# Feed-forward stage of a retention layer: weight loads in parts, features two units ahead, biases and gating on VectorE

**Profiler page.** One profiled execution on the slowest core, in us unless ns is written; L12 is line 12 of the kernel. 1 busy time (PEld: TensorE's weight loads), 2 busy tenths in 40 slices (PEclk: granted clock), 3 DMA queues, 4 the chain that ended last, 5 costly groups with the idle time before them and its releaser, 6 DMA issues.

```text
span 1290.1 us, 19230 instructions; the slowest of 8 cores (1284.7 to 1290.1 us)
## 1 busy us (share of the span) xinstructions
PE 1018.9 (79%) x7034; PEld 623.2 (48%) x7034; DVE 393.9 (31%) x849; ACT 324.4 (25%) x698; POOL 231.0 (18%) x242
## 2 busy tenths in 40 slices
PE   0179989698951699999996603999999999999991
PEld 0024433465631456656553102766666666766660
DVE  0577600235632359568455300010101010010101
ACT  0012222113320243353344201222212222222210
POOL 1000000002310234144145200011303031111203
PEclk9999999599976799999997656999999999999996
DMA  9432202399999710110000197001112020202111
GB/s 145 138 120 109 98 1 39 76 147 117 123 118 115 117 67 1 67 50 18 34 18 17 49 309 277 1 34 66 50 50 99 1 98 1 99 28 72 49 50 49
DMA packets 15853, 100.54 MB, mean 78 GB/s; under 512 B 3092, under 2 KB 3476, under 8 KB 11796
## 3 DMA queue, kind: packets, MB, share of 16 engines
q0 software_dynamic: 3952, 35.93, 18.5%
q1 hardware_dynamic: 11668, 55.01, 12.4%
q10 hardware_dynamic: 144, 8.39, 1.9%
HBM read 110.08 MB, written 33.55 MB: 111 GB/s over the span
## 4 chain that ended last, share of the span: by engine, by line
PE 60%; DVE 14%; another core or an unknown queue 7%; DMA 7%; issue 6%; POOL 2%; ACT 2%; DVEq 1%; SPq 0%; ACTq 0%; POOLq 0%
PE pX L786 59%; DMA xg<-xseg 4%; DMA xg<-xpre 2%; POOL xg L408 2%; DVE bnst L453 2%; DVE bnst L454 1%; DVE Pm L477 1%; DVE xg L647 1%; DVE xg L644 1%; ACT xg L782 1%; PE pX L801 1%; ACT hT L775 1%; DVE mvc L457 1%; DVE xg L528 1%
## 5 line engine op out<-in xcount | busy, mean ns | idle before, releaser
L786 PE MATMUL pX<-xnT,WB 128*128 128x256 bf16 x3584 | 425.9, 279 | 69.6 <-issue 54.0
L786 PEld LDWEIGHTS pX<-xnT,WB 128*128 128x128 bf16 x3584 | 349.6, 100 | 135.9 <-issue 83.5
L786 PE MATMUL pX<-WB,hT 128*128 128x512 bf16 (+1 forms) x1088 | 242.3, 374 | 39.1 <-ACT WB L679 39.1
L786 PEld LDWEIGHTS pX<-WB,hT 128*128 128x128 bf16 x1088 | 106.7, 98 | 160.6 <-issue 40.7
L786 PE MATMUL pX<-WB 128*128 128x512 bf16 (+3 forms) x896 | 153.9, 327 | 35.9 <-DVE Pm L477 31.4
L644 DVE SCALAR_TENSOR_TENSOR xg<-pX,xg 128x1024 f32<-128x1024 f32 x16 | 19.6, 1224 | 505.9 <-ACT xg L782 464.0
L775 ACT ACTIVATE hT<-pX,b1Ts 128x256 bf16<-128x256 f32 x256 | 99.5, 479 | 207.7 <-PE pX L786 207.7
L786 PEld LDWEIGHTS pX<-WB 128*128 128x128 bf16 (+2 forms) x896 | 67.6, 105 | 118.9 <-issue 60.4
L408 POOL TENSOR_TENSOR xg<-sld,xg 128x1024 f32<-128x1024 f32 x16 | 37.4, 2337 | 454.9 <-DVE xg L647 401.7
L477 DVE TENSOR_TENSOR Pm<-pX,maskS 128x384 bf16<-128x384 f32 x128 | 65.0, 549 | 83.5 <-PE pX L786 83.4
L786 PE MATMUL pX<-WB,xg 128*128 128x512 bf16 x256 | 66.1, 397 | 13.1 <-POOL xg L400 12.5
(11 more groups left out here) (99 smaller groups left out, 750.8 us busy)
## 6 DMA issues: line engine op xcount, KB each, us to landing
xg<-xpre SPq DMA_DIRECT2D x12, 1024.0 KB, 5.9
xg<-xseg SPq DMA_DIRECT2D x8, 1024.0 KB, 5.9
w1b<-w POOLq DMA_DIRECT2D x1, 8192.0 KB, 109.8
w2b<-w POOLq DMA_DIRECT2D x1, 8192.0 KB, 186.8
s_scr<-WB SPq DMA_DIRECT2D x16, 512.0 KB, 2.9
xg<-xseg SPq DMA_DIRECT2D x16, 512.0 KB, 4.7
sld<-s_scr SPq DMA_DIRECT2D x16, 512.0 KB, 3.3
out<-sld POOLq DMA_DIRECT2D x16, 512.0 KB, 3.0
```

Source lines behind the costliest of these rows:

```text
L786: return t.matmul(o, lhsT, rhs, start=start, stop=stop, skip_group_check=True, **kw)
```

**Timings so far.**

| | before |
|---|---|
| time, median of 3 runs | 1357.72 us (1292.75 to 1392.39) |
| the profiled execution | 1291.87 us, span 1290.1 us |
| span of the eight cores | 1284.7 to 1290.1 us |
| PE busy over the span | 1018.9 us (79%) |
| DVE, ACT, POOL busy | 393.9, 324.4, 231.0 us |
| granted TensorE clock, mean of the slowest core | 0.914 |
| chain that ended last, by engine | PE 60%, DVE 14%, DMA or unknown queue 14%, issue 6% |

**Computes.**

```python
x = L0_attn_x                                   # (2, 8192, 1024) f32
xn = _layernorm(x, axis=-1)
# s: 16 heads of 64, Q = xn@Wq+bq, K, V alike
#    scores = Q K^T / 8 * decay mask (0.99**(i-j), causal); retained = scores @ V
#    normed = layernorm(retained)*gamma + beta; G = sigmoid(xn@Wg+bg)
#    s = (normed * G) @ Wo + bo
s = _L0_attn_ref(xn, ...)
h = jax.nn.gelu(jnp.einsum('bse,eh->bsh', xn, w1) + b1, approximate=False)   # 1024 -> 4096
g = _silu(jnp.einsum('bsh,he->bse', h, w2) + b2)                             # 4096 -> 1024
return x + s * g
```

**Modification.** w1 is stored feature tile by feature tile, and each quarter of it loads as soon as the projection weights in its place have been used for the last group (K, V, Q, then G); w2 loads in six parts, each behind the last reader of its place. The first 16 feature banks (a bank is two tiles of 128 features by 256 tokens) are made in the tail of the last group, around its sums and its output projection; from then on unit u of outputs is followed by the features of unit u + 2, with two buffers for h and the three PSUM banks of the projections. The bias rows that TensorE multiplied by ones are gone: VectorE adds b_o to s and b_2 to the outputs. The gating moves from GpSimd to VectorE and goes by 512 columns; GpSimd only issues the stores. Core of the diff:

```diff
@@ numbering of the three PSUM banks @@
-    for step in range(-1, NG + 1):
+    for step in range(-1, NG):
...
+    for i in range(8 * NU):
+        if i == 12:
+            for k in range(4):
+                num["W%d" % k, NG - 1] = len(num)
+        num["H", i] = len(num)
@@ places @@
-    def w1S(c0, n):
-        return WB1[:, c0:c0 + n]
+    def w1S(dht, dm):
+        return WB1[:, 1024 * dht + 128 * dm:1024 * dht + 128 * dm + 128]
+    def w2S(dht, c0, n):
+        o = 8192 + 1024 * dht if dht < 24 else 1024 * (dht - 24)
+        return WB2[:, o + c0:o + c0 + n]
+    hU = [small, hT]
+    yb = [xg23[:, 0:512], xg23[:, 512:1024]]
+    th = [xg23[:, 1024:1536], xg23[:, 1536:2048]]
-    pH = [X0, X1]
@@ sync_program @@
-        e.wait_ge(s_w1h, 16)
-        pj_full(e, "G3", NG - 1)
-        e.dma_start(out=w1S(0, 32768), in_=w1b.ap()).then_inc(s_w1, 16)
...
+            if g == NG - 2:
+                e.wait_ge(s_w1h, 16)
+                for j in range(3):
+                    pj_full(e, ("K3", "V3", "Q3")[j], NG - 1)
+                    e.dma_start(out=WB1[:, 8192 * j:8192 * j + 8192],
+                                in_=w1b[:, 8192 * j:8192 * j + 8192]).then_inc(s_w1[j], 16)
+            if g == NG - 1:
+                pj_full(e, "G3", NG - 1)
+                e.dma_start(out=WB1[:, 24576:32768], in_=w1b[:, 24576:32768]).then_inc(s_w1[3], 16)
+                e.wait_ge(s_w2h, 16)
+                e.wait_ge(s_rt, 8 * NG)
+                e.dma_start(out=w2S(0, 0, 8192), in_=w2b[:, 0:8192]).then_inc(s_w2[0], 16)
+                e.dma_start(out=w2S(8, 0, 4096), in_=w2b[:, 8192:12288]).then_inc(s_w2[1], 16)
+                e.wait_ge(s_sd[0], 16 * (NG - 1))
+                e.wait_ge(s_sd[1], 16 * (NG - 1))
+                e.dma_start(out=w2S(12, 0, 4096), in_=w2b[:, 12288:16384]).then_inc(s_w2[2], 16)
+        for i, (dht, n) in enumerate([(20, 4), (24, 8), (16, 4)]):
+            if i == 0:
+                e.wait_ge(s_as, 8 * NG)
+            elif i == 1:
+                pj_full(e, "W3", NG - 1)
+            else:
+                e.wait_ge(s_sd[0], 16 * NG)
+                e.wait_ge(s_sd[1], 16 * NG)
+            e.dma_start(out=w2S(dht, 0, 1024 * n), in_=w2b[:, 1024 * dht:1024 * (dht + n)]).then_inc(s_w2[3 + i], 16)
+        for q in range(4 * NG):
+            n, c = q // 2, 512 * (q % 2)
+            if q >= 4:
+                e.wait_ge(s_od[q % 4], 16 * (q // 4))
+            e.dma_start(out=xg01[:, 512 * (q % 4):512 * (q % 4) + 512],
+                        in_=xseg[:, 512 * q:512 * q + 512]).then_inc(s_fx[q % 4], 16)
+            if q >= 2:
+                e.wait_ge(s_po, q - 1)
+            e.dma_start(out=sld[:, 512 * (q % 2):512 * (q % 2) + 512],
+                        in_=s_scr[128 * n:128 * n + 128, c:c + 512]).then_inc(s_fs[q % 2], 16)
@@ gpsimd_program @@
-            e.tensor_tensor(scrB, sld[:, :], scrA, ALU.mult).then_inc(s_po1, 1)
...
-            e.tensor_tensor(sld[:, :], xb, scrB, ALU.add).then_inc(s_po, 1)
...
+        for q in range(4 * NG):
+            n, c = q // 2, 512 * (q % 2)
+            e.wait_ge(s_po, q + 1)
+            e.dma_start(out=out[128 * n:128 * n + 128, c:c + 512],
+                        in_=xg01[:, 512 * (q % 4):512 * (q % 4) + 512]).then_inc(s_od[q % 4], 16)
@@ vector_program @@
-            v.scalar_tensor_tensor(scrB, y[:, :], 0.5, scrA, ALU.mult, ALU.mult).then_inc(s_dv, 1)
...
-            v.scalar_tensor_tensor(scrA, y[:, :], 0.5, scrB, ALU.mult, ALU.add).then_inc(s_g2, 1)
+        for q in range(4 * NG):
...
+            v.wait_ge(s_fs[q % 2], 16 * (q // 2 + 1))
+            v.tensor_tensor(so, so, boB[:, c:c + 512], ALU.add)
+            v.wait_ge(s_yf, q + 1)
+            v.tensor_tensor(yb[q % 2], y, bvB[:, c:c + 512], ALU.add).then_inc(s_yb, 1)
+            v.wait_ge(s_th, q + 1)
+            v.scalar_tensor_tensor(yb[q % 2], th[q % 2], 1.0, yb[q % 2], ALU.add, ALU.mult).then_inc(s_dv, 1)
...
+            v.scalar_tensor_tensor(so, yb[q % 2], 0.5, so, ALU.mult, ALU.mult).then_inc(s_dv, 1)
...
+            v.wait_ge(s_fx[q % 4], 16 * (q // 4 + 1))
+            v.tensor_tensor(xq, xq, so, ALU.add).then_inc(s_po, 1)
@@ scalar_program @@
+        def gelus(i):
+            p, h = pj_bank("H", i), hU[(i // 8) % 2]
+            pj_full(a, "H", i)
+            for sub in range(2):
+                lt, dht = 2 * (i % 8) + sub, 2 * (i % 16) + sub
+                ins = a.activation(h[:, 256 * lt:256 * lt + 256], p[:, 256 * sub:256 * sub + 256],
+                                   AF.Gelu, bias=b1Ts[:, dht:dht + 1])
+            ins.then_inc(pj_used("H", i), 1)
+        def tanhs(q):
+            a.wait_ge(s_yb, q + 1)
+            a.activation(th[q % 2], yb[q % 2], AF.Tanh, scale=0.5).then_inc(s_th, 1)
+        for i in range(7):
+            gelus(i)
         scaled(NG - 1, 0)
+        gelus(7)
+        gelus(8)
         scaled(NG - 1, 1)
+        for i in range(9, 12):
+            gelus(i)
         for k in range(4):
             s_rows(NG - 1, k)
...
+        for i in range(12, 16):
+            gelus(i)
+        for u in range(NU):
+            if u + 2 < NU:
+                for i in range(8 * u + 16, 8 * u + 24):
+                    gelus(i)
+                    if u % 2 == 1 and i % 2 == 0:
+                        tanhs(2 * (u - 1) + (i % 8) // 2)
@@ tensor_program @@
-            mm(pj_bank(name, g), orbS[0:1, :], boB[0:1, 512 * ns:512 * ns + 512],
-               False, True).then_inc(s_pj[PJ[name, g] % 3], 1)
...
+        def features(i):
+            g = i // 16
+            p = pj_bank("H", i)
+            pj_free("H", i)
+            if g == 0 and i % 4 == 0:
+                t.wait_ge(s_w1[i // 4], 16)
+            for sub in range(2):
+                dht = 2 * (i % 16) + sub
+                for dm in range(NDM):
+                    ins = mm(p[:, 256 * sub:256 * sub + 256], w1S(dht, dm),
+                             xnT[:, 2048 * dm + GRP * g:2048 * dm + GRP * g + GRP], dm == 0, dm == NDM - 1)
+            ins.then_inc(s_pj[PJ["H", i] % 3], 1)
+        def outputs(u):
+            half = u % 2
+            for it in range(2):
+                for ns in range(2):
+                    q = 2 * (u - half) + 2 * it + ns
+                    if half == 0 and q >= 4:
+                        t.wait_ge(s_yb, q - 3)
+                    for lt in range(16):
+                        dht = 16 * half + lt
+                        if u == 0 and it == 0 and ns == 0 and lt in (0, 8, 12):
+                            t.wait_ge(s_w2[{0: 0, 8: 1, 12: 2}[lt]], 16)
+                        if u == 1 and it == 0 and ns == 0 and lt in (0, 4, 8):
+                            t.wait_ge(s_w2[{0: 5, 4: 3, 8: 4}[lt]], 16)
+                        if it == 0 and ns == 0 and lt % 2 == 0:
+                            pj_copied(t, "H", 8 * u + lt // 2)
+                        ins = mm(pY[it][:, 512 * ns:512 * ns + 512],
+                                 hU[u % 2][:, 256 * lt + 128 * it:256 * lt + 128 * it + 128],
+                                 w2S(dht, 512 * ns, 512), lt == 0 and half == 0, lt == 15 and half == 1)
+                    if half == 1:
+                        ins.then_inc(s_yf, 1)
+        features(0)
+        features(1)
         ret_sums(NG - 1)
+        for i in range(2, 12):
+            features(i)
         for k in range(4):
             s_out(NG - 1, k)
...
+        for i in range(12, 16):
+            features(i)
...
+        for u in range(NU):
+            outputs(u)
+            if u + 2 < NU:
+                for i in range(8 * u + 16, 8 * u + 24):
+                    features(i)
```

More of the change, by code:

```diff
@@ L28 @@
 D256 = float(D ** 256)
+NU = 2 * NG
 FILL = ["K0", "Q0", "K1", "Q1", "V0", "K2", "Q2", "K3", "Q3", "V1",
@@ L108, in build_nc @@
     b_k = din("b_k", [1, DM])
-    b_o = din("b_o", [1, DM])
-    b_2 = din("b_2", [1, DM])
+    b_o = din("b_o", [128, DM])
+    b_2 = din("b_2", [128, DM])
     bqT = din("bqT", [128, NDM])
@@ L142, in build_nc @@
     xg23 = SB("xg23", [128, 2048], F32)
[L143 to L147, removed]
+    small = SB("small", [128, 4608], BF16)
     identS = SB("identS", [128, 128], BF16)
@@ L158, in build_nc @@
     bkB = SB("bkB", [1, DM], BF16)
-    boB = SB("boB", [1, DM], BF16)
+    boB = SB("boB", [128, DM], BF16)
     bqTs = SB("bqTs", [128, NDM], F32)
@@ L193, in XH @@
         return WB2[:, 8192 + c0:8192 + c0 + n]
-    def w1S(c0, n):
-        return WB1[:, c0:c0 + n]
-    def w2S(c0, n):
-        return WB2[:, c0:c0 + n]
+    def w1S(dht, dm):
[3 more added lines that the diff above has]
+        return WB2[:, o + c0:o + c0 + n]
     zB = WB2[0:1, 14336:15360]
@@ L217, in build_nc @@
     sqb = [hT[:, 3072:3584].bitcast(F32), hT[:, 3584:4096].bitcast(F32)]
-    b2B = Pm[0:1, 0:1024]
+    Pm = small[:, 0:1536]
+    xnb = [small[:, 1536:2560], small[:, 2560:3584]]
+    state = small[:, 3584:4608].bitcast(F32)
+    hU = [small, hT]
+    yb = [xg23[:, 0:512], xg23[:, 512:1024]]
+    th = [xg23[:, 1024:1536], xg23[:, 1536:2048]]
```

(78 more changed lines are left out.)

**Forecast.** TensorE was taken to bound the feed-forward stage; 752 us to its start, plus 8 x 55.8, less 28.4 of early features, plus 9 of tail gave 1179 us of span. Forecast 1182 us, 8 times in 10 between 1160 and 1250.

**After the run.** Faster: a run takes 9.1% less time than it did.

The time is 1175.32 us in the median (1174.6 to 1236.07), a ratio of 0.9087 to before (95% interval 0.9061 to 0.9113). Two of the executions before (1357.72 and 1392.39 us) and one after (1236.07 us) were disturbed and the ratio leaves them out, so that 1175 us stands against about 1293 us.

The account below looks back on a forecast made before the run.

Parts of the forecast that it names:

- the first term: Weight load ahead of the feed-forward stage: loading in parts takes TensorE's 53.9 us standstill from 742 to 796 off the path.
- Filling the last group's tail: First group's features, 28.4 us, fill the idle and slow stretch ahead of 742 us; that stage then ends at about 752 us.
- The sum: Whole span: 752 + 8 x 55.8 - 28.4 + 9 = 1179 us, about 1181 us of time.
- the 32 bias matmuls of the feed-forward stage: Feed-forward stage: four bias matmuls, 4 x 0.257 us, leave each group.
- The stall of 1.65 us per group: Feed-forward stage: TensorE's idle time of about 1.65 us per group (9.9 us over six groups) goes.
- The tail at the end: From TensorE's last work to the span's end: estimated 9 us, with 512-column chunks on VectorE and no second load wait.
- stay hidden: Feed-forward stage: VectorE's five new passes of some 0.65 us per chunk fit in 14 us per chunk, costing no time.
- The feared drop of the clock: Feed-forward stage: without rests TensorE's clock falls to about 0.8, adding some 105 us to 418; time about 1287 us.
- the eight groups: Feed-forward stage: 55.8 us per group instead of 58.45, less 28.4 us for first features already made.

**Why the prediction was right, and where its terms were off.**

**The main cause.** The weights of the feed-forward stage no longer make TensorE wait. Before, it stood still for 54.0 us ahead of the first features. With the loads in parts put into the kernel before, with their places in the queue and in memory and nothing else, the time fell from 1291.6 to 1236.2 us, 55 us of the 118 us gained. The prediction named this as the first term and gave it its size, the idle stretch of 53.9 us, and that held.

**What in the load mattered.** It was not only that it came in one piece. The w1 load left at 743.3 us because it stood behind two stores in its queue; issued ahead of them, still whole, it brought the time to 1260.5 us. Counted in this order, 31 of the 55 us were the order of the queue and 24 us the parts. The prediction did not separate the two. The parts matter because w1 and w2 are 16.8 MB, which moved at some 320 GB/s: even with w1 first in the queue, w2, issued whole at 748.5 us, landed 18.6 us after TensorE wanted it. In parts, three quarters of w1 left at 677 to 679 us and half of w2 at 715 to 718 us.

**Filling the last group's tail** was said to move the end of the groups to 752 us with all first features made. The outputs began at 742.9 us. The mechanism held: with the features put back behind the last output projection the kernel took 1190.8 us, 15.5 us more, with an 11.1 us idle stretch back in the trace. The gain has two parts there, the idle time and what came after it: the granted clock was 0.50 in the 10 us in which the idle stretch ended and 0.61 on average in the next 10 us, and the output projection with its four bias matmuls took 15.3 us (726.8 to 742.1), against 7.07 us in the changed kernel, where the granted clock stayed at 1.00. Levels of 0.5 and 1.0 are 1.2 and 2.4 GHz. The Trainium skill, "TensorE: Matmul & The Clock Gate", section "What's actually happening", says that an idle array is clocked at half rate and activity releases it; the trace agrees, with these two stretches.

**The term that was missing.** The outputs were to begin at 752 us and began 9 us earlier. The sum took only the 32 bias matmuls of the feed-forward stage as lying on the path; the 32 behind the output projections of the groups, which the change also leaves out, lay on it too. With all 64 put back on TensorE the outputs, ahead of which only those of the groups run, began at 752.6 us, 9.7 us later, and the kernel took 1196.9 us, 21.6 us more.

**The stall of 1.65 us per group**, in which TensorE waited for gelu, went, 11.4 us over seven groups, as the sum had it. The sum did not say which part of the change removes it. It is not the lead of the features: with each group's features again made right ahead of its outputs the kernel took 1174.3 us. Before, the gelus stood in ScalarE's queue behind a tanh that waited 5.3 us for GpSimd, and GpSimd no longer computes there; that this change alone suffices was not run and stays open.

**The tail at the end** was put at 9 us and measured 13.6 us, against 27.1 us before. The mis-sized step is VectorE's pace, which the prediction put at five passes of some 0.65 us in 14 us per chunk: one chunk of 512 columns takes it 4.39 us with the wait for tanh (1158.26 to 1162.65 us), while TensorE delivers one every 3.46 us at the end. That the passes "stay hidden" holds on the average of a group, but not in the last four chunks, where VectorE ends up 2.9 us late; with the bias matmuls put back, where TensorE delivers one every 3.87 us, it is 1.6 us late. The last store and the end of the program take another 6.8 us.

**The feared drop of the clock** to about 0.8 in a stage without rests, for which the prediction had no row, did not come: from 710 us to the end of the matmuls the granted clock is 1.00.

**How close the sum came** is in part luck. The outputs began 9.1 us earlier than it said, the eight groups took 1.2 us less (416.8 against 418.0 us) and the tail 4.6 us more: the two larger errors partly cancel, and the span is 1173.3 us instead of 1179.

The ledger of the two profiled spans, which are of different cores: the groups up to the last sums 7.4 us (714.6 to 707.2, with 28 of the 32 bias matmuls of the output projections), the wait for the weights 54.0, the slow first features behind it 1.5 (15.5 us, against 14.0 in the run with the parts alone), the stall before gelu 11.4, the bias matmuls of the feed-forward stage 8.5 (8 x 1.06, four in a row), the tail of the last group, idle and slow, 20.5, and the end 13.5: 116.8 us, the difference of 1290.1 and 1173.3. The 20.5 us are what is left of the 95.9 us that TensorE's work behind the last sums' start got shorter; the run with the features put back shows 15.5 of them, and the rest was not taken apart.

**What to carry to other kernels.**

Ask of a weight load first when it was issued and what stands ahead of it in its queue, then how large it is: issuing one load ahead of two stores was worth 31 us here, and cutting the loads by the places that fall free gave 24 us more. Idle time of TensorE that waits on a chain of other engines can be filled with the next stage's first work; here it paid twice, since the granted clock stayed at 1.00. Count bias rows multiplied by ones in every stage in which TensorE sets the pace, also outside the one being looked at.

**What the runs showed of the hardware.**

A bias matmul with a one-row weight between matmuls with full 128-row weights cost 0.42 us, where a full matmul of the same 512 columns cost 0.216 us. The price lies in the two changes between full and one-row weights: starts are 0.31 us apart going in and 0.32 us coming out. The one-row weight load of 0.09 us begins together with its matmul (both at 1127.57 us), and the full load behind it only as the next full matmul starts (1127.88 us), while full loads run alongside the full matmuls ahead of them. Four bias matmuls in a row, as at the end of a group before, took 1.06 us: starts 0.31, 0.23, 0.22 and 0.22 us apart, and 0.31 us to the next full one. So four together cost little more than two and a half of them alone.

Two loads of 8.4 MB issued within 3 us of each other from two queues took 51.7 and 51.9 us, so that w1, which was wanted first, landed at 795.0 us, nearly as late as w2 (797.9 us); one after the other they took 30.0 and 29.4 us. The Trainium skill, "DMA: Bandwidth & Descriptors", section "Issuing engines are not separate DMA queues", says that transfers from different issuing engines run on the same 16 DMA engines and interleave; these numbers agree.
